# Perceiver block: context turned in the query stage, projection's first heads prepared in the last attention step, weight scales by TensorE turns

### What does this kernel compute?

```
x = x + xattn(layernorm(x), ctx)       # x 4x128x1024, ctx 4x2048x256, 16 heads
x = x + attn(layernorm(x))
x = x + ffn(layernorm(x))              # weights scaled by their largest magnitude, rounded to fp8

def xattn(q, kv):
    q_big   = einsum('bshk,hkq->bshq', (q @ Wq.T), w_kc_q)
    kv_rope = kv * cos + rotate_half(kv) * sin
    q_r = einsum('bshq,hqr->bhsr', q_big, W_qr)
    k_r = einsum('bld,hdr->bhlr', kv_rope, W_kr)
    attn = softmax(einsum('bhsr,bhlr->bhsl', q_r, k_r))
    ctx_lat = einsum('bhsd,hkd->bshk', einsum('bhsl,bld->bhsd', attn, kv_rope), w_kc_kv)
    return ctx_lat.reshape(b, s, H * K) @ Wo.T

scale_w = max(max(abs(w)) / 448, 1e-6)       # one number for each of w_fc and w_proj
```

### What does the change do?

- The eight chunks of row 0's context are turned in the query projection, two in each of the pairs 3 to 6, between queries and folds, in three banks; `kt_hi` and `kt_lo` are held from there on.
- The buffers of the output projection are held from before cross attention. Its first two weight tiles are loaded, split, and the first two sources split, in the last step of cross attention.
- Both weight scales are made in the first step of row 2, with two transposes of the row maxima on TensorE and one reduction on VectorE; both reductions over the partitions on GpSimd go away, the one in the middle block too.

```diff
@@ query_projection, tensor @@
                     queries(p).then_inc(q_summed, 1)
+                    if p == context_from:                      # 3
+                        pe.wait_ge(rope.ready, LQ)
+                    if 0 <= p - context_from < LQ:
+                        for c in range(2):
+                            context.tensor(pe, 0, 2 * (p - context_from) + c, context_banks)
                     if p + 1 < NP:
                         folds(p + 1)
@@ scalar @@
                     queries_out(p)
+                    if 0 <= p - context_from < LQ:
+                        for c in range(2):
+                            context.scalar(act, 0, 2 * (p - context_from) + c, context_banks)
@@ vector @@
                     mix_out(p + 1)
+                    if 0 <= p - context_from < LQ:
+                        for c in range(2):
+                            context.vector(dve, 0, 2 * (p - context_from) + c, context_banks)
                     fold_out(p + 1)
@@ cross_attention, sync, step @@
+                    if kind == "end":
+                        sp.wait_ge(keyed, LQ * NS)
+                        following.sync_first(sp)
@@ gpsimd @@
-                rope.rotate(pool, 1)
-                fc_scales.gpsimd(pool)
-                rope.rotate(pool, 2)
-                rope.rotate(pool, 3)
+                for b in range(1, B):
+                    rope.rotate(pool, b)
+                following.gpsimd_first(pool)
@@ tensor @@
+                def spread_maxima(g):
+                    pe.wait_ge(scales, 1)
+                    pe.wait_ge(lat_ready, 2 * g - 1)
+                    for w in range(2):
+                        cols = slice((2 + w) * P, (3 + w) * P)
+                        mm = pe.transpose(m_bank[:, cols], row_max[:, w:w + 1].broadcast_to([P, P]), mem.ident[:, :])
+                    mm.then_inc(spread, 1)
+                    pe.wait_ge(scales, 2)
...
                     turn(g, 0, 1)
+                    if kind == "row_start" and b == 2:
+                        spread_maxima(g)
...
-                pe.wait_ge(rope.ready, LQ)
-                for c in range(2 * LQ):
-                    turn_context(0, c, first_banks)
-                pe.wait_ge(kt_lo_ready, 2 * LQ)
                 keys(0, 0, 0, 0)
@@ scalar, step @@
                     latent_out(g, 0, b, p)
+                    if kind == "end":
+                        following.scalar_weights(act)
+                        following.scalar_sources(act)
...
                     normalised(g, 1, u)
@@ vector, step @@
                     lo_chunk(g, 0, 1)
+                    if kind == "row_start" and b == 2:
+                        dve.wait_ge(scales, 1)
+                        dve.wait_ge(spread, 1)
+                        dve.tensor_reduce(all_max[:, :], m_bank[:, 2 * P:4 * P].rearrange("p (w t) -> p w t", w=2),
+                                          AX_X, ALU.max).then_inc(scales, 1)
...
+                        if kind == "row_end" and b == 1:
+                            dve.wait_ge(w_seen, NW)
+                            dve.tensor_reduce(row_max[:, :], w_max[:, :].rearrange("p (w t) -> p w t", w=2), AX_X,
+                                              ALU.max).then_inc(scales, 1)
...
                 steps(dve, step)
+                following.vector_first(dve)
@@ middle @@
-                cross_out.sync_first(sp)
                 sp.dma_start(x[:, :, :], x_dram.rearrange("b s d -> s b d")).then_inc(x_in, 16)
...
-                cross_out.gpsimd_first(pool)
-                scales.gpsimd(pool)
...
-                cross_out.scalar_weights(act)
-                cross_out.scalar_sources(act)
...
-                scales.vector_first(dve)
-                scales.vector_last(dve)
-                cross_out.vector_first(dve)
                 cross_out.vector(dve)
```

More of the change, by code:

```diff
@@ L254, in rotate, with turned_context, chunk, tensor @@
             pool.wait_ge(self.ready, 4 * b + q + 1)
-def query_projection(nc, mem, rope, x, xn, x_dram, ident_dram, xt_hi, xt_lo, q_lat, wq_dram, wlat_dram,
+def turned_context(mem, rope, kt_hi, kt_lo):
+    turned, hi_ready, lo_ready = [mem.sem(f"xa_{n}") for n in ("kt_turned", "kt_hi", "kt_lo")]
+    def chunk(c):
+        return c % CT, c // CT, slice(c // CT * W, (c // CT + 1) * W)
+    def tensor(pe, b, c, banks):
+        if c >= len(banks):
+            pe.wait_ge(lo_ready, 2 * LQ * b + c - len(banks) + 1)
+        d, q, _ = chunk(c)
+        for t in range(QT):
+            mm = pe.transpose(banks[c % len(banks)][:, t * P:(t + 1) * P],
+                              rope.kv[:, q * QT + t, d * P:(d + 1) * P], mem.ident[:, :])
+        mm.then_inc(turned, 1)
+    def scalar(act, b, c, banks):
+        act.wait_ge(turned, 2 * LQ * b + c + 1)
+        d, _, cols = chunk(c)
+        act.copy(kt_hi[:, d, cols], banks[c % len(banks)][:, :]).then_inc(hi_ready, 1)
+    def vector(dve, b, c, banks):
+        dve.wait_ge(hi_ready, 2 * LQ * b + c + 1)
+        d, _, cols = chunk(c)
+        dve.tensor_tensor(kt_lo[:, d, cols], banks[c % len(banks)][:, :], kt_hi[:, d, cols].bitcast(F32),
+                          ALU.subtract).then_inc(lo_ready, 1)
+    stage = Stage()
+    stage.tensor, stage.scalar, stage.vector = tensor, scalar, vector
+    stage.turned, stage.lo_ready = turned, lo_ready
+    return stage
+def query_projection(nc, mem, rope, context, x, xn, x_dram, ident_dram, xt_hi, xt_lo, q_lat, wq_dram, wlat_dram,
                      tables, ctx_dram):
@@ L277, in query_projection @@
         q_summed, q_ready = mem.sem("qp_q_summed"), mem.sem("qp_q_ready")
+        context_banks, context_from = mem.bank[5:8], 3
         norm = layer_norm(mem, own, "n1", x, xn)
@@ L430, in _, with cross_attention @@
                     mix_out(p + 1)
+                    if 0 <= p - context_from < LQ:
+                        for c in range(2):
+                            context.vector(dve, 0, 2 * (p - context_from) + c, context_banks)
                     fold_out(p + 1)
-def cross_attention(nc, mem, rope, q_lat, lat, ctx_dram, wkr_dram, wkv_dram, ffn_dram, w_max, w_scale, w_inv,
+def cross_attention(nc, mem, rope, context, kt_hi, kt_lo, following, lat_ready, q_lat, lat, ctx_dram, wkr_dram, wkv_dram, ffn_dram, w_max, w_scale, w_inv,
                     ffn8_dram):
@@ L447, in two @@
             return [sb(f"{name}{u}", shape, dt) for u in range(2)]
-        kt_hi, kt_lo = sb("kt_hi", [P, CT, L], F32R), sb("kt_lo", [P, CT, L], F32R)
         kn = sb("kn", [P, LT, 2 * DC], F32R)
@@ L465, in cross_attention @@
         o_bank, m_bank = mem.bank[5:7], mem.bank[7]
-        first_banks, ctx_banks = mem.bank, mem.bank[0:3]
-        kt_turned, kt_hi_ready, kt_lo_ready = [mem.sem(f"xa_{n}") for n in ("kt_turned", "kt_hi", "kt_lo")]
+        ctx_banks = mem.bank[0:3]
+        kt_turned, kt_lo_ready = context.turned, context.lo_ready
         kn_hi_ready, kn_lo_ready = mem.sem("xa_kn_hi"), mem.sem("xa_kn_lo")
@@ L478, in cross_attention @@
         wkv_in = [mem.sem(f"xa_wkv_in{u}") for u in range(2)]
-        lat_summed, lat_ready = mem.sem("xa_lat_summed"), mem.sem("xa_lat_ready")
+        lat_summed = mem.sem("xa_lat_summed")
         w_in = [mem.sem(f"xa_w_in{u}") for u in range(2)]
@@ L483, in cross_attention @@
         sum_ready, rounded_ready, stored = mem.sem("xa_sum"), mem.sem("xa_rounded"), mem.sem("xa_stored")
-        fc_scales = weight_scales(mem, own, "fc", w_max, w_scale, w_inv, 0)
+        row_max, all_max = sb("row_max", [P, 2]), sb("all_max", [P, 2])
+        scales, spread = mem.sem("xa_scales"), mem.sem("xa_spread")
         def steps(engine, step):
@@ L506, in ahead_exists @@
             return type(g) is not int or g + n < NS
-        def chunk(c):
-            return c % CT, c // CT, slice(c // CT * W, (c // CT + 1) * W)
         with nc.Block() as block:
@@ L664, in step @@
                         for c in range(3):
-                            turn_context(b + 1, c, ctx_banks)
+                            context.tensor(pe, b + 1, c, ctx_banks)
                         turn_out(g - 1, 1)
@@ L723, in _ @@
             def _(act):
[L724 to L727, removed]
                 def rows_hi(b, q):
@@ L793, in step @@
                         for c in range(3):
-                            context_hi(b + 1, c, ctx_banks)
+                            context.scalar(act, b + 1, c, ctx_banks)
                     elif more:
@@ L811, in step @@
                         if kind == "row_start" and b == 2:
-                            act.wait_ge(fc_scales.step, 4)
+                            act.wait_ge(scales, 5)
                         scale_tile(g, 0)
@@ L839, in _ @@
                 stage(0, 0, 0, 0)
-                for c in range(2 * LQ):
-                    context_hi(0, c, first_banks)
                 for c in range(LQ):
@@ L852, in _ @@
             def _(dve):
[L853 to L857, removed]
                 def rows_lo(b, q):
@@ L932, in step @@
```

(42 more changed lines are left out.)

### What did one profiled run look like?

One profiled execution on the slowest core, in us unless ns is written; L12 is line 12 of the kernel. 1 busy time (PEld: TensorE's weight loads), 2 busy tenths in 40 slices (PEclk: granted clock), 3 DMA queues, 4 the chain that ended last, 5 costly groups with the idle time before them and its releaser, 6 DMA issues. The chain is left out here.

```text
span 1710.6 us, 26821 instructions
## 1 busy us (share of the span) xinstructions
PE 1592.6 (93%) x9546; PEld 1301.7 (76%) x9546; DVE 1113.0 (65%) x1883; ACT 829.8 (49%) x1394; POOL 313.9 (18%) x166
## 2 busy tenths in 40 slices
PE   7997999989999989999899995999999999997988
PEld 6985888868888777888688885787788888785433
DVE  4116776676776678777777773447766666547887
ACT  2124545554545465657666655234565565333353
POOL 0600500002300007000000001453334443340000
PEclk9998999999999999999999998999999999998999
DMA  8610423323323232212112213333445444321543
GB/s 319 223 60 24 154 83 93 106 64 127 105 83 100 68 104 94 74 65 81 59 67 73 74 62 136 95 115 126 157 161 205 148 166 165 99 86 50 155 119 120
DMA packets 65554, 191.00 MB, mean 112 GB/s; under 512 B 7232, under 2 KB 11456, under 8 KB 64704
## 3 DMA queue, kind: packets, MB, share of 16 engines
q1 hardware_dynamic: 65472, 189.89, 33.4%
HBM read 170.98 MB, written 18.87 MB: 111 GB/s over the span
## 5 line engine op out<-in xcount | busy, mean ns | idle before, releaser
L66 PE MATMUL bank<-xa_kn,xa_pt_hi 128*128 128x256 f32 x1024 | 301.6, 295 | 0.0
L68 PE MATMUL bank<-xa_kn,xa_pt_lo 128*128 128x256 f32 x1024 | 289.9, 283 | 0.0
L67 PE MATMUL bank<-xa_kn,xa_pt_hi 128*128 128x256 f32 x1024 | 289.8, 283 | 0.0
L900 DVE TENSOR_TENSOR xa_pt_lo<-bank,xa_pt_hi 128x512 fp32r<-128x512 f32 x256 | 173.7, 689 | 109.9 <-ACT xa_pt_hi L751 105.4
L751 ACT CAST xa_pt_hi<-bank 128x512 fp32r<-128x512 f32 x256 | 147.5, 592 | 145.2 <-PE bank L591 144.2
L66 PEld LDWEIGHTS bank<-xa_kn,xa_pt_hi 128*128 128x128 f32 x1024 | 195.7, 191 | 14.9 <-issue 11.2
L67 PEld LDWEIGHTS bank<-xa_kn,xa_pt_hi 128*128 128x128 f32 x1024 | 196.2, 192 | 4.0
L68 PEld LDWEIGHTS bank<-xa_kn,xa_pt_lo 128*128 128x128 f32 x1024 | 195.7, 191 | 0.0
L747 ACT CAST xa_kr_hi<-bank 128x512 fp32r<-128x512 f32 x128 | 75.2, 587 | 214.2 <-PE bank L68 214.2
L1093 POOL TENSOR_TENSOR op_w_lo<-op_w,op_w_hi 128x1024 fp32r<-128x1024 f32 x32 | 77.7, 2432 | 496.5 <-ACT op_w_hi L1068 489.5
L883 DVE TENSOR_SCALAR_CACHE_REDUCE xa_probs<-bank 128x512 f32<-128x512 f32 x256 | 165.3, 683 | 2.3 <-PE bank L619 2.3
(11 more groups left out here) (159 smaller groups left out, 3159.8 us busy)
## 6 DMA issues: line engine op xcount, KB each, us to landing
xa_w_tile<-in_ffn SPq DMA_DIRECT2D x96, 512.0 KB, 3.6
sa_w<-in_wqkv SPq DMA_DIRECT2D x48, 512.0 KB, 5.0
sa_f_raw<-in_ffn SPq DMA_DIRECT2D x32, 512.0 KB, 4.2
ml_w<-ffn SPq DMA_DIRECT2D x64, 256.0 KB, 2.7
qp_wlat<-in_wlat SPq DMA_DIRECT2D x16, 576.0 KB, 6.1
qp_wq<-in_wq SPq DMA_DIRECT2D x16, 512.0 KB, 4.5
rope_kv<-in_ctx SPq DMA_DIRECT2D x4, 2048.0 KB, 10.2
xa_wkv<-in_wkv SPq DMA_DIRECT2D x32, 256.0 KB, 2.6
```

The lines of the kernel that those rows point to most:

```text
L66: pe.matmul(out, w_hi, m_hi, start=first, stop=False)
L67: pe.matmul(out, w_hi, m_lo, start=False, stop=False)
L68: return pe.matmul(out, w_lo, m_hi, start=False, stop=last)
L900: dve.tensor_tensor(pt_lo[:, rows, :], t_bank[c % 2][:, :].rearrange("p (t s) -> p t s", s=S), pt_hi[:, rows, :].bitcast(F32), ALU.subtrac ...
```

### What were the times without the change?

| what | value |
|---|---|
| time, median of 3 runs | 1711.25 us (1710.29 to 1712.33) |
| the profiled execution: time, span | 1712.38 us, 1710.6 us |
| mean granted TensorE clock | 0.974 |
| busy: PE, DVE, ACT, POOL | 1592.6 (93%), 1113.0 (65%), 829.8 (49%), 313.9 us (18%) |
| query projection, last matmul starts at | 121.36 us |
| cross attention, last copy starts at | 1052.47 us |
| longest single wait of PE (for op_s of L1109) | 19.3 us |
| next longest single wait (for the first weights, L332) | 10.2 us |
| L1109, low part of a projection source: mean of one | 2.09 us |

### Faster or slower?

New time over old: 0.9929, so faster.

| | before | after |
|---|---|---|
| time, median | 1710.77 us (1708.57 to 1712.33) | 1699.51 us (1698.63 to 1699.70) |
| ratio after / before | | 0.9929, 95% interval 0.9912 to 0.9946 |
| span of the profiled execution | 1710.6 us | 1697.7 us |

The account below looks back on a forecast made before the run. The prediction took TensorE to bound the kernel and summed 15.4 us (end of cross attention) + 1.5 (context) - 1.8 (scales) to a gain of about 15 us: 1696.3 us, between 1692.5 and 1701.

Parts of the forecast that it names:

- the end of cross attention: First matmul of the projection, at 1071.69 after 19.25 us of waiting for op_s, was to start near 1056.3, 15.4 us earlier.
- the last xa_mixed: End of cross attention: two casts and two sources on ScalarE, 3.2 us, were to delay it by 2.1 us from 1050.30.
- the two op_s: End of cross attention: VectorE makes them beside a busy GpSimd at 2.09 us each on average, ending near 1056.
- The third head's weights: Output projection: loaded behind x, they were to arrive just in time, at a loss of up to 1 us.
- The scales: First step of row 2: TensorE waits once, about 1.8 us, until VectorE has made two low parts and reduced the maxima.
- The context: Start of cross attention: keys start 5.2 us earlier, less 3.7 us for transposes added to the query stage, gaining 1.5 us.
- The danger that was named: Query stage, pairs 3 to 6: turns leave waits that drop the clock, losing 19 us, 1715.5 us; slower had chance 0.02.
- VectorE's price beside GpSimd: End of cross attention: one op_s beside a busy GpSimd was taken as 2.09 us on average.

### Why was the prediction right, and where its sum was wrong?

The main cause is the end of cross attention. The prediction said that TensorE stood there for 19.25 us because VectorE was held by GpSimd's reduction of the maxima over the partitions, and that with the reduction gone and the first two heads prepared in the last step the projection starts 15.4 us earlier. It started 15.33 us earlier relative to the last but one copy of cross attention (1071.69 less 1056.85, plus the 0.49 by which that copy came later, 1049.36 for 1048.87). Each term was near: relative to the same copy the last xa_mixed slipped by 1.66 us for 2.1 (1052.45 - 1050.30 - 0.49), and the two op_s took 4.30 us for 4.2. The third head's weights, forecast just in time at a loss of up to 1 us, cost nothing: TensorE doesn't wait in the projection. The 0.76 us that its first row lost go with the clock, 0.53 in the first 5 us of the projection against 0.72 before.

Two parts share that gain and overlap. With the heads still prepared in the middle block the kernel took 1702.45 us, and in its trace the change of blocks, from that copy to the first row added to x, was 10.65 us shorter than before; with GpSimd's reduction kept and the heads prepared, 7.84 us; with both, 14.57. Either part alone gives more than half of the gain, and the second one then adds 3.92 or 6.73 us.

The forecast was a gain of 15 us; the medians give 11.3 and the traces 12.9. The time of 1699.51 us lies in the range, 3.2 us above the 1696.3 that were forecast. These terms missed, or were right for another reason:

- **The scales.** In the first step of row 2 TensorE was to wait about 1.8 us, until VectorE had made two low parts and reduced the maxima. The wait was 6.6 us, since VectorE comes out of the row's change with 4.63 us of low parts of the next context still to do, which the prediction left out. But what it cost was less: with the transposes of the maxima and TensorE's wait moved later in the same step, 2.2 and 1.6 us of other waits appeared, and the difference was 0.85 us in all; it was 1.88 just ahead of a stretch in which that kernel had the lower clock (0.88 against 1.00). So the cost came near the 1.8 by luck: the wait was over three times as long, and most of it hid others.
- **A term that was missing.** With the second scale's two small tensors gone from the middle block, every buffer of self attention lies 64 bytes lower, and a head takes 18.50 us instead of 18.27. From head 4 to head 16 that is 2.74 us. With two unused tensors put back the heads took 18.27 us again, and swapping the larger buffers in the kernel before had no effect. This is the largest of the terms that the sum lacked.
- **The context.** The forecast was a gain of 5.2 us by the earlier start of the keys, less 3.7 for the turns in the query stage, or 1.5 us. The turns cost 3.27 us, the keys start 5.06 us earlier: 1.79 us at that point. But with the context turned in cross attention again the kernel took 1698.94 us, no more than with the move. The second step of row 0 then lost 1.07 us in the changed kernel: VectorE's low part of the next key weights took 1.49 us instead of 0.43 beside GpSimd's rotation of row 1, and TensorE waited 0.9 us for it. With the move undone it took 1.96 us and the step lost 1.53, so it is no price of the move. It is a meeting of two engines in time: GpSimd starts when row 1's context has landed, 10.8 us after its issue in the changed kernel and 11.5 with the move undone, but 9.9 in the kernel before, where the long instruction was the one behind it, for which nobody waited. All five kernels that make the scales by TensorE's transposes lost 0.4 to 1.5 us there and the other three nothing; why the transfer took longer in them stays open. Nor can the runs tell what the move is worth.
- **The change from row 0 to row 1** lost 1.30 us in the changed kernel and nothing in the one with the maxima transposed later, which has the same instructions here. The granted clock between 376 and 390 us was 0.76 in the changed kernel, against 0.88 in the kernel before and in that other one; such a mean is a stretch at 1.2 GHz and the rest at 2.4. Of the five kernels that make the scales by TensorE's transposes, four had 0.76 and lost 0.7 to 1.4 us; the three with GpSimd's reductions had 0.88 and lost nothing. Whether the change makes the longer stretch likelier stays open. The start of the kernel gained 1.36 us, of which 0.9 are a shorter wait for the first weights, and nearly cancels this; no part of the change does it, and the kernels of the experiments gained between 0.04 and 0.84 there.

The danger that was named, that the turns in the query stage leave waits that drop the clock for four stages, didn't come: the clock in the last pair was 0.84, as in the kernel before in the same stretch, and it was 1.00 from 72 to 113 us. Of the four pairs that got turns three grew by 0.88 us and one by 0.63; eight transposes at the pitch of the trace before are 0.92. The context was rotated at 70.65, 2.1 us before its first turn at 72.78, as forecast.

VectorE's price beside GpSimd was taken from the trace as 2.09 us. That is the mean of all 32 op_s, with those beside an idle GpSimd among them: four in a row right behind the reduction took 0.69 us each, and the median of the 32 is 2.37. The two of the last step took 1.55 and 2.83 us beside a busy GpSimd, 4.30 together, so the sum held partly by luck. The Trainium skill's GPSIMD Engine Reference, section "Specifications", says that GpSimd's SBUF interfaces are shared with VectorE and that VectorE instructions with two SBUF inputs contend for them; this instruction has two, and the rows agree.

### What carries over to other kernels?

Where two parts of a change act on one wait, price each alone and both together: here they were worth 10.65, 7.84 and 14.57 us. A wait put into TensorE's order for a small VectorE result is as long as everything that VectorE has ahead of it there, and costs less by the waits that it hides. A loss in one trace is put down to a part of the change only when it goes with that part: 1.07 us seemed to be the price of the earlier turns, and were 1.53 without them. After a change of allocations compare the period of the loops that weren't touched: 2.7 of 12.9 us were lost here to a shift of 64 bytes.

### What did the runs show of the hardware?

- A reduction over the partitions of 0.38 us kept GpSimd idle for 7.34 us before it and 6.89 us behind it in the kernel before, and for 9.30 and 7.07 us in the changed kernel with only the scales put back; of the 9.30 about 1 us is the end of the block, the rest waits for nothing that the profile shows. Its cost is thus about 15 us of the engine, not 0.38. The kernel before, behind its reduction:

```profile
1077.06 4.81 POOL L1093 TENSOR_TENSOR op_w_lo<-op_w,op_w_hi 128x1024 fp32r<-128x1024 f32 x2 [6.89 <-issue]
```

  The Trainium skill's GPSIMD Engine Reference, section "Instruction dispatch", says that the first call to a freshly loaded kernel pays a load of about 6 us with no visible instruction. The gap ahead of the reduction agrees with it in kind; here it was the kernel's second reduction, after one at 381.66 and plain arithmetic since, and a gap of the same size stood ahead of the plain subtraction that followed.
- 64 bytes of address in SBUF changed the time of a head of self attention, 72 matmuls of 512 columns for queries, keys and values and ten others, from 18.27 to 18.50 us at a granted clock of 1.00 (2.4 GHz), with TensorE busy throughout and no wait. No trace shows the addresses; 64 bytes are the two allocations. Four kernels with the higher addresses have the one period (the kernel before, the same with the larger buffers swapped, the one with GpSimd's scales, the one with two unused tensors), four with the lower ones the other.
- The same instructions on the same chip differ by about 1 us at single places. At a row's change, behind waits of TensorE of 2.2 and 1.6 us in each, the granted clock between 376 and 390 us was 0.76 in the kernel with two unused tensors and 0.88 in the one with the maxima spread later, that is, it stood at 1.2 GHz for twice as long in the first; the first lost 1.34 us there and the second nothing.
